# Softmax division moved ahead of the turn in a local attention, and full-width last chunk in its feed-forward

## The edit

The exponentials are multiplied by the reciprocals of their sums before they are turned. The product then needs no division, and ScalarE copies it straight into the operand of the output projection. The turns of the product, their copies and their buffers go; the turn of the exponentials and what follows come one step later, output and residual two steps earlier. ScalarE copies both halves of the turned probabilities. In the feed-forward the last chunk's weights are gathered into one 128-column operand, and the last product of the output uses all 128 rows, with zeros in the upper half.

```diff
-    outT, o, den = A(2, L), A(2, 2, P), A(2, 2, 2)
+    top, bias, sums, den = A(2, 2, 2), A(2, 2, 2), A(3, 2, 2), A(2, 2, 2)
...
             def turn_probs(u):
-                pe.wait_ge(S.probs_done, u + 1)
+                pe.wait_ge(S.probs_scaled, u + 1)
                 for s in range(2):
                     if u:
                         pe.wait_ge((S.pair0_stored, S.pair1_stored)[s], u)
-                    if u >= 5:
-                        pe.wait_ge((S.back0_stored, S.back1_stored)[s], u - 4)
...
-            def turn_out(u):
-                pe.wait_ge(S.outT_stored, u + 1)
-                pe.wait_ge(S.side_added, min(u + 4, UNITS))
-                if u:
-                    pe.wait_ge(S.out_stored, u)
-                for i in range(2):
-                    ins = nc.tensor.transpose(K.bank[SM[i]][:, 3 * P:4 * P], outT[:, u % 2, i * P:(i + 1) * P],
-                                              K.ident[:])
-                ins.then_inc(S.out_turned, 1)
-
-            def turn_back(u):
-                pe.wait_ge(S.out_stored, u + 1)
-                pe.wait_ge(S.pair0_stored, min(u + 4, UNITS))
-                pe.wait_ge(S.pair1_stored, min(u + 4, UNITS))
-                if u:
-                    pe.wait_ge(S.back0_stored, u)
-                    pe.wait_ge(S.back1_stored, u)
-                for i in range(2):
-                    ins = nc.tensor.transpose(K.bank[TB[i]][:, 3 * P:4 * P], o[:, u % 2, i, :], K.ident[:])
-                ins.then_inc(S.oT_done, 1)
-
             def output(b):
...
             for t in range(STEPS):
-                if (u := unit_of(t - LEAD - 4)) is not None:
-                    turn_out(u)
                 if (u := unit_of(t - LEAD)) is not None:
                     scores(u)
-                if (u := unit_of(t - LEAD - 5)) is not None:
-                    turn_back(u)
-                if (u := unit_of(t - LEAD - 1)) is not None:
+                if (u := unit_of(t - LEAD - 2)) is not None:
                     turn_probs(u)
-                if (u := unit_of(t - LEAD - 2)) is not None:
+                if (u := unit_of(t - LEAD - 3)) is not None:
                     products(u)
                 if (n := tile_of(t - 2)) is not None:
                     turn_qk(n, 0)
@@ -4397,9 +4366,9 @@
                 if (n := tile_of(t)) is not None:
                     project(n, 2)
                     project(n, 0)
+                if (b := batch_of(t - LEAD - 7)) is not None:
+                    output(b)
                 if (b := batch_of(t - LEAD - 9)) is not None:
-                    output(b)
-                if (b := batch_of(t - LEAD - 11)) is not None:
                     turn_x(b)
...
             def store_probs(u):
-                a.wait_ge(S.probsT_done, 2 * u + 1)
-                if u >= 2:
-                    a.wait_ge(S.out_done, u - 1)
-                nc.scalar.copy(probsT[:, u % 2, 0, :], K.bank[TB[0]][:, 0:3 * P]).then_inc(S.pair0_stored, 1)
+                for s in range(2):
+                    a.wait_ge(S.probsT_done, 2 * u + s + 1)
+                    if u >= 2:
+                        a.wait_ge(S.out_done, u - 1)
+                    nc.scalar.copy(probsT[:, u % 2, s, :], K.bank[TB[s]][:, 0:3 * P]
+                                   ).then_inc((S.pair0_stored, S.pair1_stored)[s], 1)
 
             def store_out(u):
+                b, m = divmod(u, PAIRS)
                 a.wait_ge(S.out_done, u + 1)
-                if u >= 2:
-                    a.wait_ge(S.out_turned, u - 1)
-                nc.scalar.copy(outT[:, u % 2, :], K.bank[X][:, 0:L]).then_inc(S.outT_stored, 1)
-
-            def store_back(u):
-                b, m = divmod(u, PAIRS)
-                a.wait_ge(S.oT_done, u + 1)
-                a.wait_ge(S.probsT_done, 2 * min(u + 5, UNITS) - 1)
                 if m == 0 and b >= 2:
                     a.wait_ge(S.y_done, b - 1)
-                nc.scalar.copy(oT[:, b % 2, m, 0:P], K.bank[TB[0]][:, 3 * P:4 * P]).then_inc(S.back0_stored, 1)
+                nc.scalar.copy(oT[:, b % 2, m, :], K.bank[X][:, 0:L]).then_inc(S.outT_stored, 1)
 
...
-            def store_probs(u):
-                v.wait_ge(S.probsT_done, 2 * u + 2)
-                if u >= 2:
-                    v.wait_ge(S.out_done, u - 1)
-                nc.vector.tensor_copy(probsT[:, u % 2, 1, :], K.bank[TB[1]][:, 0:3 * P]).then_inc(S.pair1_stored, 1)
-
-            def normalise(u):
+            def divide(u):
                 v.wait_ge(S.probs_done, u + 1)
-                nc.vector.reciprocal(den[:, u % 2, :, :], sums[:, u % 5, :, :]).then_inc(S.vector_step, 1)
-                v.wait_ge(S.out_turned, u + 1)
-                v.wait_ge(S.scores_done, min(u + 5, UNITS))
-                if u >= 2:
-                    v.wait_ge(S.oT_done, u - 1)
+                nc.vector.reciprocal(den[:, u % 2, :, :], sums[:, u % 3, :, :]).then_inc(S.vector_step, 1)
                 v.wait_ge(S.vector_step, u + 1)
-                for i in range(2):
-                    ins = nc.vector.tensor_tensor(o[:, u % 2, i, :].rearrange("p (s d) -> p s d", s=2),
-                                                  K.bank[SM[i]][:, 3 * P:4 * P].rearrange("p (s d) -> p s d", s=2),
-                                                  spread(den[:, u % 2, i, :], HD), ALU.mult)
-                ins.then_inc(S.out_stored, 1)
-
-            def store_back(u):
-                b, m = divmod(u, PAIRS)
-                v.wait_ge(S.oT_done, u + 1)
-                v.wait_ge(S.probsT_done, 2 * min(u + 5, UNITS))
-                if m == 0 and b >= 2:
-                    v.wait_ge(S.y_done, b - 1)
-                nc.vector.tensor_copy(oT[:, b % 2, m, P:2 * P], K.bank[TB[1]][:, 3 * P:4 * P]).then_inc(S.back1_stored, 1)
+                for i, at, width in blocks:
+                    ins = nc.vector.tensor_tensor(probs[:, u % 3, :, at:at + width], probs[:, u % 3, :, at:at + width],
+                                                  spread(den[:, u % 2, i, :], width), ALU.mult)
+                ins.then_inc(S.probs_scaled, 1)
 
...
-                if (u := unit_of(t - LEAD - 4)) is not None:
-                    normalise(u)
                 if (u := unit_of(t - LEAD)) is not None:
                     tops(u)
+                if (u := unit_of(t - LEAD - 1)) is not None:
+                    divide(u)
                 if (n := tile_of(t - 2)) is not None:
                     norms(n, 1)
                     rotate(n, 1)
-                if (u := unit_of(t - LEAD - 5)) is not None:
-                    store_back(u)
-                if (u := unit_of(t - LEAD - 1)) is not None:
-                    store_probs(u)
                 if (n := tile_of(t - 1)) is not None:
                     norms(n, 0)
                     rotate(n, 0)
-                if (b := batch_of(t - LEAD - 9)) is not None:
+                if (b := batch_of(t - LEAD - 7)) is not None:
                     residual(b)
 
...
-    x_in = A(2, 2, D)
+    x_in, w_last = A(2, 2, D), A(KT, P)
...
+            for c in range(2):
+                at = (c * HT + HT - 1) * P
+                nc.gpsimd.tensor_copy(w_last[:, :, c * PART:(c + 1) * PART], w1[:, :, at:at + PART]).then_inc(S.last_copied, 1)
...
+                if n == HT - 1:
+                    pe.wait_ge(S.last_copied, 2)
...
-                    for c in range(2):
-                        at = (c * HT + f) * P
-                        ins = mm(nc, bank[c * PART:(c + 1) * PART, 0:L],
-                                 [(w1[:, k, at:at + PART], xn[:, b % 2, k, :]) for k in range(KT)])
+                    ins = mm(nc, bank[:, 0:L],
+                             [(w_last[:, k, :], xn[:, b % 2, k, :]) for k in range(KT)])
...
-                             [(hid[:, b % 2, f, i * P:(i + 1) * P], w2[:, f, :]) for f in range(HT - 1)] +
-                             [(hid[0:PART, b % 2, HT - 1, i * P:(i + 1) * P], w2[0:PART, HT - 1, :])])
+                             [(hid[:, b % 2, f, i * P:(i + 1) * P], w2[:, f, :]) for f in range(HT)])
...
+            nc.vector.memset(hid[PART:P, :, HT - 1, :], 0.0)
```

More of the change, by code:

```diff
@@ L67, in signals_of_even_turns @@
     S.y_added = S.gelu_done = sem("y_added_or_gelu_done")
-    S.table_done = S.slots_loaded_2 = sem("table_done_or_slots_loaded_2")
+    S.table_done = S.slots_loaded_2 = S.last_copied = sem("table_done_or_slots_loaded_2_or_last_copied")
     S.slot_done = S.k_stored = sem("slot_done_or_k_stored")
@@ L152, in signals_of_odd_turns @@
     S.first_stored = S.pre_normed = sem("odd_first_stored_or_pre_normed")
-    S.back_loaded_0 = S.out_stored = sem("odd_back_loaded_0_or_out_stored")
+    S.back_loaded_0 = S.out_stored = S.probs_scaled = sem("odd_back_loaded_0_or_out_stored_or_probs_scaled")
     S.back_loaded_1 = S.outT_stored = sem("odd_back_loaded_1_or_outT_stored")
@@ L4197, in local_attention @@
     UNITS = B * PAIRS
-    STEPS = UNITS + LEAD + 8
+    STEPS = UNITS + LEAD + 6
     SM, TB, X, F, M = (0, 1), (2, 3), 4, (5, 6), 7
```

(59 more changed lines are left out.)

## The program it belongs to

```
def local_attention(q, k, v):
    ...
    sim = jnp.einsum('bhwid,bhwjd->bhwij', bq, bk)
    ...
    sim = jnp.where(mask, -jnp.finfo(sim.dtype).max, sim)
    attn = jax.nn.softmax(sim, axis=-1)
    out = jnp.einsum('bhwij,bhwjd->bhwid', attn, bv)
    return out.reshape(b, h, n, d)
...
o = local_attention(q, k, v)
o = o.transpose(0, 2, 1, 3).reshape(b, n, INNER)
x = x + o @ wo
h = shift_token(x)
...
h = h @ w1 + b1
a, g = jnp.split(h, 2, axis=-1)
h = a * jax.nn.gelu(g, approximate=False)
x = x + h @ w2 + b2
```

## The kernel as it stood

| what | value |
|---|---|
| time, median of 3 (lowest to highest) | 2656.38 us (2656.29 to 2656.98) |
| span of the profiled execution | 2656.6 us |
| TensorE, VectorE, ScalarE, GpSimd busy over the span | 87%, 53%, 39%, 26% |
| first attention exponential of layer 0, last of layer 1 (line 4444) | at 1857.8 and 2474.4 us |
| VectorE between 1900 and 2050 us, mean of one: scaling (line 4550), copy back (4561), copy of probabilities (4539), reciprocal (4543) | 286, 286, 548, 168 ns |
| same stretch: VectorE multiplication of 128x256 (line 4587) and of 128x512 (line 4592) | 424, 681 ns |
| same stretch, ScalarE: copy of probabilities (line 4454), copy back (4468) | 481, 278 ns |
| TensorE's waits between 1850 and 2500 us for the exponentials (line 4319) and before the turns of lines 4347 and 4359 | 5.5 us, 2.3 us and 3.1 us |
| same stretch, TensorE's waits for the normed keys from GpSimd (line 4291) | 4.4 us in 4 waits, the longest 1.9 us |

### Profiler output for the unedited kernel

How to read it: one execution, slowest core, us unless ns; L and a number is a source line. 1 busy time by engine, 2 the same in 40 slices (tenths; PEclk the granted TensorE clock), 3 DMA queues, 4 the chain that set the end, 5 groups by cost and what they waited for, 6 DMA issues and landing times. The chain is left out here.

```text
span 2656.6 us, 38842 instructions
## 1 busy us (share of the span) xinstructions
PE 2298.0 (87%) x12968; PEld 1651.9 (62%) x12968; DVE 1419.3 (53%) x4229; ACT 1042.2 (39%) x2653; POOL 696.8 (26%) x669
## 2 busy tenths in 40 slices
PE   7994499988869969995698899698999898999898
PEld 5773377765547648873387666464566675466676
DVE  3565022256658857665133666454776443677454
ACT  2443111135516610063143366343666332666432
POOL 1012311110014424412544100563433101433110
PEclk9997699979959979996799899799999999999899
DMA  9113211075000010030253211300000000000000
GB/s 232 39 72 157 85 42 51 16 164 42 1 7 1 1 42 1 19 132 28 91 172 109 94 25 33 153 1 32 1 2 1 1 1 1 1 1 1 21 24 20
DMA packets 112242, 127.38 MB, mean 48 GB/s; under 512 B 46515, under 2 KB 100021, under 8 KB 110256
## 3 DMA queue, kind: packets, MB, share of 16 engines
q1 hardware_dynamic: 103312, 103.91, 14.7%
q0 software_dynamic: 8736, 20.99, 2.2%
HBM read 79.93 MB, written 47.90 MB: 48 GB/s over the span
## 5 line engine op out<-in xcount | busy, mean ns | idle before, releaser
L461 PE MATMUL bank<-weights,work 128*128 128x256 f32 (+5 forms) x1768 | 463.1, 396 | 17.1 <-DVE weights L2542 8.1
L461 PE MATMUL bank<-work,weights 128*128 128x256 f32 (+3 forms) x1680 | 409.7, 404 | 18.1 <-DVE work L4844 10.8
L461 PEld LDWEIGHTS bank<-weights,work 128*128 128x128 f32 (+2 forms) x1768 | 314.9, 191 | 113.3 <-issue 66.1
L461 PEld LDWEIGHTS bank<-work,weights 128*128 128x128 f32 (+1 forms) x1680 | 300.0, 189 | 99.4 <-DVE work L4844 14.3
L845 POOL TENSOR_TENSOR work<-work,minus_half 128x2 f32<-128x2 f32 x96 | 69.3, 722 | 849.0 <-DVE work L838 849.0
L461 PE MATMUL bank<-weights,x_feat 128*128 128x512 f32 (+2 forms) x576 | 214.6, 507 | 15.7 <-ACT weights L4420 10.0
L870 ACT COPY x_feat<-bank 128x512 f32<-128x512 f32 x80 | 46.6, 584 | 299.2 <-PE bank L862 298.8
L461 PEld LDWEIGHTS bank<-weights,x_feat 128*128 128x128 f32 x576 | 107.8, 199 | 74.9 <-issue 49.1
L4444 ACT ACTIVATE work<-work 128x128 f32<-128x128 f32 (+1 forms) x256 | 137.0, 543 | 1.6 <-DVE work L4531 1.6
L461 PE MATMUL bank<-x_feat,weights 128*128 128x256 f32 (+3 forms) x400 | 117.9, 472 | 19.9 <-PEq L247 15.2
L1775 DVE TENSOR_TENSOR work<-bank,work 128x384 f32<-128x384 f32 (+1 forms) x64 | 31.4, 491 | 189.7 <-ACT work L1693 189.7
(11 more groups left out here) (465 smaller groups left out, 4686.7 us busy)
## 6 DMA issues: line engine op xcount, KB each, us to landing
weights<-in_weights SPq DMA_DIRECT2D x1, 12296.0 KB
weights<-in_weights SPq DMA_DIRECT2D x1, 9360.0 KB
weights<-in_weights SPq DMA_DIRECT2D x1, 8488.0 KB
work<-rows_in SPq DMA_DIRECT2D x62, 129.0 KB
rows_in<-ident SPq DMA_DIRECT2D x2, 3968.0 KB, 44.0
weights<-rows_back SPq DMA_DIRECT2D x8, 768.0 KB, 4.9
work<-rows_in SPq DMA_DIRECT2D x8, 645.0 KB, 4.2
rows_in<-ident SPq DMA_DIRECT2D x2, 2560.0 KB, 34.1
```

The lines of the kernel that those rows point to most:

```text
L461: ins = nc.tensor.matmul(out, lhsT, rhs, start=(i == 0), stop=(i == len(pairs) - 1))
```

## Forecast, written ahead of the run

The prediction took TensorE to bound the local attention. Transposes 38, waits 3, drain 4 and feed-forward 3, less 1 for copies and memset, made 47 us saved, so 2609 us, range 2594 to 2629.

## Timing with the edit

New time over old: 0.9832, so faster.

The kernel takes 2610.86 us (median of 4 runs, 2608.53 to 2611.56) where the kernel before took 2656.34 us in the same comparison. The ratio is 0.9832, with a 95% interval of 0.9818 to 0.9846: 45 us less, about 1.7%. The forecast was 2609 us with a range of 2594 to 2629.

A forecast was written before the change was run, and what follows sets the result against it.

The forecast's parts named there:

- TensorE bounds the attention: Local attention: TensorE is the bound, busy 49.5 of 50 us, with VectorE at 36 and ScalarE at 32.
- Four transposes per unit hold the queue for 0.60 us, in 64 units 38 us: Attention, TensorE's queue: removing four transposes per unit saves 0.32 and 0.28 us, 64 x 0.60 = 38 us.
- The waits in front of the transposes go in part, 3 us: Attention, both layers: of some 11 us of waits before these transposes and those of the exponentials, 3 us go.
- The shorter drain gives 4 us: Attention's end: two steps and their four hand-overs fewer save 2 us per layer, 4 in all.
- The division on VectorE and the copy on ScalarE cost nothing: Attention, off the path: VectorE slightly ahead per unit, ScalarE gains 0.48 and loses 0.28 us; both near 75% busy.
- The feed-forward gives 3 us, less 1 for its copies: Feed-forward: 0.2 us saved on each of 16 batches, 3 us; new copies and memset cost under 1 us.
- The strongest way to the other side: Attention: TensorE waits 1.9 us for keys at 32 tiles, 61 us lost for 38 saved, 2679 us; slower had chance 0.04.

## Review

### Why the prediction was right, and which of its terms were not

The forecast, 2609 us, and the direction held; the measured time is 2610.86 us. That the sum came so close is luck: the transposes gave some 20 us and not 38, the waits and the drain 6 to 10 and not 7, the feed-forwards 14 and not 2, and the profiled executions differ by 3 us more in code that is the same. Two large errors, on opposite sides, cancelled.

The main cause of the measured outcome: TensorE is the bound of the attention and of the feed-forward of layer 0, and its queue became shorter. In the steady attention a batch of four units fell from 28.64 to 26.90 us when the sixteen transposes went. In the feed-forward of layer 0 a batch fell from 17.98 to 16.84 us when the narrow stationary operands (64 rows or 64 columns) went. In that of layer 1 it fell from 18.50 to 17.64, and all of that came with the full rows: with them alone it was 17.64, with the gathered hidden chunk alone 18.50 as before. In the profiled executions the attentions lost 30.5 us, the feed-forwards 13.7, and unchanged code ahead of them happened to take 3.2 us less. With the attention changed alone the kernel took 29.4 us less than before, so that some 16 of the 45 us belong to the feed-forwards.

- **TensorE bounds the attention.** Right. It was busy for 49.5 of 50 us before, and putting four unread transposes per unit back into the new kernel brought the batch back from 26.90 to 28.64 us exactly.
- **Four transposes per unit hold the queue for 0.60 us, in 64 units 38 us.** This step failed, twice over. First, starts were read across a change of operand shape: of the 0.32 and 0.28 us, only 4 x 0.109 = 0.436 us belonged to the transposes. The other 0.16 us is the price of going between a full operand and one of 64 rows, and the matmuls beside them pay it now: the projection ahead holds the queue for 0.96 in place of 0.86 us, the turn of the probabilities for 0.81 in place of 0.75. Second, not every unit lies in the stretch where TensorE is the bound. With four unread transposes per unit put back into the new kernel, the two attentions took 9.2 and 10.9 us more, 20 us in all, and the whole kernel 17 us more.
- **The waits in front of the transposes go in part, 3 us.** Not seen as such: in the attention of layer 0 other waits took their place. The view of waits of the kernel after, on TensorE, from 1818.8 to 2062.6 us, shows 5.5 us for the keys (3.4 us before) and 3.4 us for ScalarE's copy of the product of the unit before (line 4432), which stands behind the exponentials in ScalarE's list. All three waits for it lie behind 2023 us, where no projections are left to fill TensorE's queue:

```profile
PE bank L4290 <- POOL work L4262: 5.5, 5, 1.7
PE bank L461 <- ACT weights L4389: 4.6, 10, 0.7
...
PE bank L4328 <- ACT weights L4432: 3.4, 3, 1.9
```

- **The shorter drain gives 4 us.** Too low in layer 0, together with the waits; in layer 1 it can't be told. With as many transposes as before but the new order, the attention of layer 0 was 4.5 us shorter than before, and three kernels with the old attention agree there within 0.2 us. In layer 1 it was 5.8 us shorter than in the kernel before, but that one had a lower granted clock there (0.93 in its last 24 us): two other kernels with the same old attention took 2.3 and 4.2 us less. So the two layers gave 6 to 10 us in all. Output two steps earlier is worth up to 3.4 us of it: with only that put back, the attentions took 1.8 and 1.6 us more in the trace, the whole kernel no more than its noise. The rest is found by subtraction alone. It goes with the hand-overs (turn out, scaling, turn back, copy) that no longer stand between a product and its output; no run shows it by itself.
- **The division on VectorE and the copy on ScalarE cost nothing.** Right in the steady part, with two readings off. VectorE was to come out 0.3 us per unit ahead, but its busy time in the attention of layer 0 was 168.2 us before and 167.8 after. And a unit lasts 7.16 us before and 6.72 after (a quarter of a batch), not 6.2; VectorE is busy for 75% of it now and ScalarE for 69%. TensorE waited for the division 0.7 us in all there, twice.
- **The feed-forward gives 3 us, less 1 for its copies.** This step failed too, and low: it gave 13.7 us by the two traces, 14.3 against the old feed-forward behind the new attention. The prediction priced the two-at-a-time halves of the hidden chunk and took 0.2 us per batch. It put next to nothing on the 64-row chunk of the output, which took as long as a full one and broke a run of equal operands in each of the batch's two products, four changes of shape. Each of them costs 0.20 us. With all 128 rows used there and nothing else changed, the batch of layer 0 lost 0.79 us, the feed-forwards 11.2 us and the kernel 14.4 us. The gathered hidden chunk gave 0.36 us per batch in layer 0, and in layer 1 nothing: TensorE waited that much longer for VectorE's normed x. Its copies may cost up to 1 us per layer and not in all: in layer 0, TensorE waited for the first normed x by 4.2 to 4.9 us in the five kernels with the copies and by 3.7 to 3.8 in the three without them.
- **The strongest way to the other side**, TensorE waiting 1.9 us for the keys at every tile, did not come. Its mechanism showed itself when the scores were issued behind the turn of the probabilities: 0.45 us of wait for the keys twice per batch, and the whole kernel some 16 us slower than with the change as it is. So the place of the scores in the step has a part in keeping this rival away.

### What to carry to other kernels

Price an instruction on a pipelined engine from starts within a run of its own shape, and price each change of shape apart: taking out what stands at the change doesn't take out the change. A narrow operand that saves no streamed columns costs two changes; padding it with zeros to the full shape was worth 0.79 us in a batch of 18 here. Multiply a saving by the units that lie in the stretch where the engine is the bound, not by all of them, and before reordering to save a gap, ask which engine's chain starts later by it.

### What the runs showed of the hardware

- A change between stationary operands of 128x128 and 64x128 cost TensorE 0.20 us in fp32 at 2.4 GHz, at both edges of a narrow chunk; within one shape, starts of 128x256 matmuls lie 0.216 us and of 128x128 transposes 0.109 us apart. In the attention, where 64-row scores stand among projections and 128x128 transposes, one change fewer gave 0.16 us; it left a direct step from 64 rows to 64 columns, which cost no more than one change. The eight instructions on 128x64 operands start in pairs, 0.013 us apart, so that all eight took 1.02 us, where four on full operands took 0.86.
- The same stretch of code (attention of layer 1) took 252.0, 254.0 and 256.3 us in three kernels that share it; behind its last score it took 22.4 us at a granted clock of 1.00 and 24.0 us at 0.93. So a gain of 2 to 6 us on this kernel is read from the period of a steady batch, which repeated to 0.01 us, and not from medians: with the gathered chunk alone the kernel took 6.9 us less, and the traces differ by 1.8 us in the feed-forwards, the only code that it changes.
